# A five-layer graph GRU on one Trainium2 core: transposes of the state moved from TensorE to DMAs

## Chip, cores, metric

One core of a Trainium2 chip. The time is that of the device, in microseconds (us), from the first to the last instruction of one execution; the figure given for a kernel is the median of several executions. TensorE is called PE in the profile, VectorE DVE, ScalarE ACT, GpSimd POOL and SyncE SP.

## What is computed

There are 128 graphs of 128 nodes, with 128 numbers per node. The first half is a gated graph network of five layers, the second half an aggregation with a two-layer network behind it. Cut to what matters:

```python
h = relu(layernorm(x))
A = (adj != 0)
for l in range(5):
    m = einsum('bnd,de->bne', h, weight[l])
    agg = einsum('bij,bid->bjd', A, m)
    gi, gh = agg @ w_ih.T + b_ih, h @ w_hh.T + b_hh      # three gates of 128 each
    r, z = sigmoid(i_r + h_r), sigmoid(i_z + h_z)
    n = tanh(i_n + r * h_n)
    h = (1 - z) * n + z * h
x = x + h * nodemask[..., None]
h = relu(layernorm(x))
agg = epsilon * h + einsum('bnm,bmd->bnd', adj, h)
h = silu(rmsnorm(agg @ W1 + b1, rms_weight))             # 512 wide
x = x + h @ W2 + b2
```

## The kernel before

**Tiles.** Four graphs make one task: a tile of 128 partitions by 512 columns. There are 32 tasks, in 16 rounds of two. Two streams (s = 0 and 1) each take one task per round. Stream 1 runs half a task behind stream 0, that is 65 positions of a task's 130 (a layer has `STEP = 26` positions, a task has five layers). What follows the five layers (`tail`: residual, second layer norm, the wide network) and what comes ahead of them (`prepare`: load, first layer norm, first node tile) run beside the layers of the other tasks.

**Precision.** A float32 value is kept as a pair of float16 tiles, a high half (HI) and a low half (LO). So each product with a weight takes three matmuls of 512 columns (`gate`): HI by HI, LO weight by HI data, HI weight by LO data.

**Two layouts.** The gates need the state with features on the partitions (`state_parts`), the aggregation over neighbours needs it with nodes on the partitions (`node_parts`). Each layer but the first of a task thus has to transpose the two halves of the state. In this kernel PE does that: `turn` makes four transposes of 128x128 into a PSUM bank (HI into `b_x`, LO into `b_h`), and ACT copies the bank to `node_parts`. For the first layer it goes the other way: layer norm gives `first_node_parts`, PE turns both halves into `b_q` (`turn_state0`), and ACT copies them to `first_state_parts` in one instruction.

**One layer of a stream** is a chain. ACT writes the HI half of the new state (`state_hi`), POOL the LO half (`state_lo`). They are turned and copied. PE aggregates (`agg_of_hi`, `agg_of_lo`); ACT and then DVE split the result in halves (`agg_hi`, `agg_lo`). PE adds it to the r gate (`input_r`) and to the candidate (`input_n`). ACT takes the sigmoid of r; PE computes the z gate (`gate_z`, which reuses the bank of r and so waits for that sigmoid); DVE forms `reset_hn` and `npre`; ACT takes the sigmoid of z and then the tanh; DVE forms `z_state`, `mix` and the new state.

**Order.** Nothing is scheduled at run time. Every engine works through a queue of its own, written by `schedule` from two tables, `AT_LAYER` and `AT_TAIL`, that give each step a position. A position only says where a step stands in the queue of its engine against that engine's other steps; the engine waits there for whatever semaphores the step names, and all behind it wait too. SP's queue holds only the loads and stores of 256 KB tiles.

**PSUM** has eight banks: three for each stream (`b_rz`, `b_h`, `b_x`) and two for the tail (`b_p`, `b_q`).

## Time and profile before

| | us |
|---|---|
| median of 3 executions (1166.65 to 1167.39) | 1167.13 |
| the profiled execution, its own time | 1166.47 |
| its span | 1164.7 |
| PE busy | 1105.2 |
| DVE busy | 993.9 |
| ACT busy | 926.7 |
| POOL busy | 679.2 |

The profiled execution is 0.7 us shorter than the median, and its time is its span and 1.8 us around it. Busy time of PE counts overlapping instructions once; since matmuls are pipelined, the duration of a single one contains time in which the next one already streams. What a group of matmuls really takes of PE is read from the distance between the starts of groups.

### The profile page before, as it was taken

How to read it: one execution, taken by the hardware profiler on the slowest of the kernel's cores; microseconds unless marked ns; L12 is line 12 of the kernel's file. 1: busy time of each engine (PE TensorE's matmuls, PEld its weight loads, DVE VectorE, ACT ScalarE, POOL GpSimd, SP SyncE). 2: the span in 40 equal slices, each digit the busy share in tenths (PEclk: the TensorE clock that was granted, in tenths of full speed). 3: DMA queues.
4: the chain of work that ended last, by engine and by line, in shares of the span. 5: the costliest groups of instructions: out<-in, count | busy, mean ns of one | idle time of the engine just before them, and what ended most of it. 6: DMA issues, size and time to landing. Idle time of an engine off the chain costs nothing.

```text
span 1164.7 us, 24662 instructions
## 1 busy us (share of the span) xinstructions
PE 1105.2 (95%) x8530; PEld 668.9 (57%) x8530; DVE 993.9 (85%) x2105; ACT 926.7 (80%) x1705; POOL 679.2 (58%) x616
## 2 busy tenths in 40 slices
PE   6799999999999999999999999999999999999885
PEld 4345666655566655556665655566555556666553
DVE  5578988898998889899888989888898988889852
ACT  2568888888888888888888888888888888888852
POOL 1125556666555666655666665566666556666654
PEclk9899999999999999999999999999999999999986
DMA  4000110101111010111101011110101111010000
GB/s 102 18 19 19 38 37 19 36 18 36 36 36 36 18 37 18 36 36 36 36 18 36 18 36 36 36 36 18 36 18 36 36 36 36 18 41 6 19 19 19
DMA packets 72174, 35.59 MB, mean 31 GB/s; under 512 B 4176, under 2 KB 71888, under 8 KB 72144
## 3 DMA queue, kind: packets, MB, share of 16 engines
q1 hardware_dynamic: 72144, 35.21, 10.7%
q8 instruction: 17, 0.28, 0.1%
q14 instruction: 13, 0.11, 0.0%
HBM read 26.81 MB, written 8.39 MB: 30 GB/s over the span
## 4 chain that ended last, share of the span: by engine, by line
PE 42%; issue 19%; POOL 16%; DVE 13%; ACT 8%; POOLq 0%; DVEq 0%; DMA 0%; SPq 0%; ACTq 0%
PE b_rz L839 16%; POOL state_parts L405 6%; POOL active L427 5%; PE b_p L977 4%; PE b_h L839 4%; PE b_x L839 4%; PE b_x L856 3%; POOL ln_rstd L388 2%; DVE x L713 2%; DVE ln_stats L626 2%; PE b_q L935 2%; ACT node_parts L490 2%; PE b_h L849 2%; POOL x_b L414 1%; DVE agg_parts L665 1%
## 5 line engine op out<-in xcount | busy, mean ns | idle before, releaser
L839 PE MATMUL b_rz<-agg_parts,w_agg 128*128 128x512 f16 x960 | 267.3, 381 | 6.4 <-DVE agg_parts L665 2.7
L405 POOL TENSOR_TENSOR state_parts<-state,state_parts 128x512 f16<-128x512 f32 x160 | 189.7, 1186 | 142.7 <-ACT state_parts L513 141.9
L839 PE MATMUL b_rz<-state_parts,w_state 128*128 128x512 f16 x768 | 230.7, 382 | 0.7
L427 POOL TENSOR_TENSOR active<-normed,sigm 128x512 f32<-128x512 f32 x128 | 163.1, 1274 | 87.4 <-ACT sigm L536 87.4
L497 ACT ACTIVATE rgate<-b_rz,gate_bias 128x512 f32<-128x512 f32 x160 | 109.5, 684 | 59.6 <-PE b_rz L839 59.6
L839 PEld LDWEIGHTS b_rz<-agg_parts,w_agg 128*128 128x128 f16 x960 | 89.8, 100 | 115.0 <-DVE agg_parts L665 45.2
L431 POOL TENSOR_TENSOR active_parts<-active,active_parts 128x512 f16<-128x512 f32 x128 | 153.8, 1202 | 1.4 <-ACT active_parts L540 1.4
L502 ACT ACTIVATE b_rz<-b_rz,gate_bias 128x512 f32<-128x512 f32 x160 | 105.8, 661 | 45.4 <-PE b_rz L839 45.4
L665 DVE TENSOR_TENSOR agg_parts<-b_x,agg_parts 128x512 f16<-128x512 f32 x160 | 110.3, 689 | 28.1 <-ACT agg_parts L494 23.7
L494 ACT ACTIVATE agg_parts<-b_x 128x512 f16<-128x512 f32 x160 | 95.6, 597 | 47.1 <-PE b_x L856 46.9
L839 PE MATMUL b_x<-agg_parts,w_agg 128*128 128x512 f16 x480 | 130.4, 381 | 0.0
L671 DVE SCALAR_TENSOR_TENSOR reset_hn<-b_h,hn_bias,rgate 128x512 f32<-128x512 f32 x160 | 119.5, 747 | 6.9 <-ACT rgate L497 4.8
L513 ACT ACTIVATE state_parts<-state 128x512 f16<-128x512 f32 x160 | 100.7, 629 | 27.0 <-DVE state L697 25.9
L506 ACT ACTIVATE ncand<-npre,bih_in 128x512 f32<-128x512 f32 x160 | 114.4, 715 | 5.5 <-DVE npre L678 1.8
L685 DVE TENSOR_TENSOR b_h<-b_rz,state 128x512 f32<-128x512 f32 x128 | 88.3, 690 | 33.5 <-ACT b_rz L502 33.5
L697 DVE SCALAR_TENSOR_TENSOR state<-nmix,b_h 128x512 f32<-128x512 f32 x160 | 109.6, 685 | 4.5
L977 PEld LDWEIGHTS b_p<-w,active_parts 128*128 128x128 f16 x1536 | 97.5, 100 | 24.9 <-POOL active_parts L431 2.1
L977 PE MATMUL b_p<-w,active_parts 128*128 128x128 f16 x1536 | 109.2, 222 | 2.1 <-POOL active_parts L431 1.5
L839 PE MATMUL b_q<-sum_parts,w 128*128 128x512 f16 x384 | 106.9, 388 | 3.9 <-DVE normed L747 3.2
L691 DVE SCALAR_TENSOR_TENSOR nmix<-b_rz,ncand 128x512 f32<-128x512 f32 x160 | 109.8, 686 | 0.4 <-ACT ncand L506 0.4
L678 DVE TENSOR_TENSOR npre<-b_x,reset_hn 128x512 f32<-128x512 f32 x160 | 108.5, 678 | 1.3
L747 DVE SCALAR_TENSOR_TENSOR normed<-b_q,b_scaled,rms_rows 128x512 f32<-128x512 f32 x128 | 95.6, 747 | 13.5 <-PE b_q L839 8.4
(132 smaller groups left out, 2104.2 us busy)
## 6 DMA issues: line engine op xcount, KB each, us to landing
xin<-in_x_dram SPq DMA_DIRECT2D x32, 256.0 KB, 2.8
adj_in<-in_adj_dram SPq DMA_DIRECT2D x32, 256.0 KB, 2.9
xres<-in_x_dram SPq DMA_DIRECT2D x32, 256.0 KB, 3.2
out_dram<-xout SPq DMA_DIRECT2D x32, 256.0 KB, 2.4
w_in<-in_L_gnn_W_dram SPq DMA_DIRECT2D x2, 256.0 KB, 4.3
gru_in<-in_L_gnn_weight_dram SPq DMA_DIRECT2D x1, 320.0 KB, 3.4
rms_w_rows<-in_L_gnn_rms_weight_dram SPq DMA_DIRECT2D x1, 256.0 KB, 3.4
w_ih_in<-in_L_gnn_w_ih_dram SPq DMA_DIRECT2D x1, 192.0 KB, 2.8
```

The source lines that it names most:

```text
L405: pool.tensor_tensor(state_parts[s][:, LO, :], state[s][:, :], state_parts[s][:, HI, :], ALU.subtract).then_inc(h_lo[s], 1)
L427: pool.tensor_tensor(active[c][:, :], normed[c][:, :], sigm[c][:, :], ALU.mult)\
L431: pool.tensor_tensor(active_parts[c][:, LO, :], active[c][:, :], active_parts[c][:, HI, :], ALU.subtract).then_inc(active_lo, 1)
L497: act.activation(rgate[s][:, :], b_rz[s][:, :], ACT.Sigmoid, bias=gate_bias[:, RST:RST + 1], scale=1.0 / GATE_SCALE).then_inc(r_ready[s], 1)
L506: act.activation(ncand[s][:, :], npre[s][:, :], ACT.Tanh, bias=bih_in[:, NEW:NEW + 1], scale=1.0 / GATE_SCALE).then_inc(n_ready[s], 1)
L665: dve.tensor_tensor(agg_parts[s][:, LO, :], b_x[s][:, :], agg_parts[s][:, HI, :], ALU.subtract)\
L671: dve.scalar_tensor_tensor(out=reset_hn[s][:, :], in0=b_h[s][:, :], scalar=hn_bias[:, 0:1], in1=rgate[s][:, :], op0=ALU.add, op1=ALU.mult)\
L678: dve.tensor_tensor(npre[s][:, :], b_x[s][:, :], reset_hn[s][:, :], ALU.add)\
L691: dve.scalar_tensor_tensor(out=nmix[s][:, :], in0=zgate[s][:, :], scalar=-1.0, in1=ncand[s][:, :], op0=ALU.add, op1=ALU.mult).then_inc(nmi ...
L697: dve.scalar_tensor_tensor(out=state[s][:, :], in0=nmix[s][:, :], scalar=-STATE_SCALE, in1=zstate[s][:, :], op0=ALU.mult, op1=ALU.add)\
L839: ins = pe.matmul(out[:, :], w[:, wp, g * P:(g + 1) * P], parts[:, ap, :], start=(first and k == 0), stop=(last and k == len(which) - 1))
L977: ins = pe.matmul(b_p[:, g * P:(g + 1) * P], active_parts[c][:, part, g * P:(g + 1) * P], w2[:, wp, c, :], start=(c == 0 and part == HI an ...
```

## The change

PE's turns and ACT's copies behind them are gone. SP issues a transposing DMA from SBUF to SBUF for each half: `flip` for `state_parts` to `node_parts` (128 KB, two for each of the layers 1 to 4 of a task), `flip_first` for `first_node_parts` to `first_state_parts` (256 KB, one for each task). PE now computes `hidden_r` for both halves ahead of the aggregation and waits for the DMAs' semaphores. The banks stay three for each stream. Both tables have new positions throughout. SP's program is written out without a loop; the others keep theirs.

```diff
+            def flip(s, part, done):
+                return sp.dma_start_transpose(node_parts[s][:, part, :].rearrange("p (g d) -> p g d", g=GRAPHS),
+                                              state_parts[s][:, part, :]).then_inc(done, 16)
+
+            def flip_first(m):
+                sp.wait_ge(node0_ready, m + 1)
+                sp.dma_start_transpose(state0_parts[:, :, :].rearrange("p a (g d) -> p (a g) d", g=GRAPHS),
+                                       node0_parts[:, :, :].rearrange("p a c -> p (a c)"))\
+                    .then_inc(state0_parts_ready, 16)
+
             def layer(s, n, l, q):
-                pass
+                if at_layer(q, "flip_hi") and l < LAYERS - 1:
+                    sp.wait_ge(h_hi[s], LAYERS * n + l + 1)
+                    flip(s, HI, node_hi[s])
+                if at_layer(q, "flip_lo") and l < LAYERS - 1:
+                    sp.wait_ge(h_lo[s], LAYERS * n + l + 1)
+                    flip(s, LO, node_lo[s])
...
+                if at(q, "flip_first"):
+                    m = order(s, n)
+                    if m > 0:
+                        sp.wait_ge(z_done[1 - s], LAYERS * (n if s == 1 else n - 1) + 1)
+                        sp.wait_ge(state0_ready, m)
+                    flip_first(m)
...
-                if at_layer(q, "copy_hi") and l > 0:
-                    act.wait_ge(turned_hi[s], (LAYERS - 1) * n + l)
-                    act.activation(node_parts[s][:, HI, :], half_view(b_x[s])[:, HI, :], ACT.Copy)\
-                        .then_inc(node_hi[s], 1)
...
-                if at_layer(q, "turn_hi") and l > 0:
-                    pe.wait_ge(h_hi[s], k - 1)
-                    turn(b_x[s], state_parts[s], HI).then_inc(turned_hi[s], 1)
...
                     else:
-                        pe.wait_ge(node_hi[s], (LAYERS - 1) * n + l)
+                        pe.wait_ge(node_hi[s], 16 * ((LAYERS - 1) * n + l))
                     aggregate(b_x[s], nodes, HI, edges[s])
```

Two lines of the table, of DVE in a layer, before and now:

```diff
-    agg_lo=1, reset=7, add_input=10, z_state=13, mix=15, new_state=16, edges=8,
+    agg_lo=1, reset=6, add_input=9, z_state=12, mix=12, new_state=13, edges=7,
```

PE's queue in the middle of a task, one layer of stream 1 from its hidden r gate to its z gate. First the kernel before (`b_q<-sum_parts,w` are the wide network's chunks, which belong to a tail):

```order
L849 MATMUL b_x<-ident,state_parts 128x128 [waits h_hi1]
...
L839 MATMUL b_rz<-state_parts,w_state 128x512 x2
L849 MATMUL b_h<-ident,state_parts 128x128 [waits h_lo1]
...
L839 MATMUL b_q<-sum_parts,w 128x512 [waits normed_ready]
...
L839 MATMUL b_rz<-state_parts,w_state 128x512
L856 MATMUL b_x<-edges,node_parts 128x128 [waits node_hi1]
...
L856 MATMUL b_x<-edges,node_parts 128x128 [waits node_lo1]
...
L839 MATMUL b_rz<-agg_parts,w_agg 128x512 [waits agg_lo1]
L839 MATMUL b_x<-agg_parts,w_agg 128x512 x3
L839 MATMUL b_q<-sum_parts,w 128x512 [waits normed_ready]
...
L839 MATMUL b_rz<-state_parts,w_state 128x512 [waits r_ready1]
```

The same layer of stream 1 in the changed kernel:

```order
L839 MATMUL b_rz<-state_parts,w_state 128x512 [waits h_hi1]
L839 MATMUL b_rz<-state_parts,w_state 128x512
L839 MATMUL b_rz<-state_parts,w_state 128x512 [waits h_lo1]
L850 MATMUL b_x<-edges,node_parts 128x128 [waits node_hi1]
...
L850 MATMUL b_x<-edges,node_parts 128x128 [waits node_lo1]
...
L839 MATMUL b_h<-state_parts,w_state 128x512 x3
L839 MATMUL b_q<-sum_parts,w 128x512 [waits normed_ready]
...
L839 MATMUL b_rz<-agg_parts,w_agg 128x512 [waits agg_lo1]
L839 MATMUL b_x<-agg_parts,w_agg 128x512 x3
L839 MATMUL b_rz<-state_parts,w_state 128x512 [waits r_ready1]
```

The two turns are gone; nothing stands between the hidden r gate and the wait for the transposed halves any more, and the z gate follows the candidate's matmuls directly, where a chunk of the tail stood between them.

SP's queue for a little over half a round, in the changed kernel; before, only the four direct DMAs stood in it:

```order
L347 DMA_TRANSPOSE node_parts<-state_parts 128x4x128 [waits h_hi0]
L347 DMA_TRANSPOSE node_parts<-state_parts 128x4x128 [waits h_lo0]
L316 DMA xin<-in_x_dram 128x4x128 [waits norm_ready0]
L347 DMA_TRANSPOSE node_parts<-state_parts 128x4x128 [waits h_hi1]
L347 DMA_TRANSPOSE node_parts<-state_parts 128x4x128 [waits h_lo1]
L352 DMA_TRANSPOSE first_state_parts<-first_node_parts 128x8x128 [waits node0_ready,state0_ready,z_done1]
L347 DMA_TRANSPOSE node_parts<-state_parts 128x4x128 [waits h_hi1]
L347 DMA_TRANSPOSE node_parts<-state_parts 128x4x128 [waits h_lo1]
L319 DMA xres<-in_x_dram 128x4x128 [waits x1_ready]
L347 DMA_TRANSPOSE node_parts<-state_parts 128x4x128 [waits h_hi0]
L347 DMA_TRANSPOSE node_parts<-state_parts 128x4x128 [waits h_lo0]
```

Each flip stands behind a wait for its own half, and a load or a first flip stands between the flips of the two streams.

## Rows read from the trace of the kernel before

**Rows 1.** The page, busy time of each engine over the span.

```profile
PE 1105.2 (95%) x8530; PEld 668.9 (57%) x8530; DVE 993.9 (85%) x2105; ACT 926.7 (80%) x1705; POOL 679.2 (58%) x616
```

**Rows 2.** Busy time by stretches: PE, PEld, DVE, ACT, POOL, then clock, DMA.

```profile
500.00:570.00 70.00, 68.88 (x545) 42.38 (x544) 63.49 (x138) 59.49 (x112) 43.67 (x39) 1.00 0.11 31
700.00:770.00 70.00, 68.56 (x557) 42.36 (x556) 63.49 (x140) 58.92 (x111) 43.26 (x39) 1.00 0.11 30
...
1130.00:1165.00 35.00, 20.03 (x115) 13.13 (x115) 8.43 (x21) 9.91 (x20) 16.60 (x16) 0.62 0.05 16
```

**Rows 3.** ACT's copies of the first state, 420 to 794 us: count, first, last.

```profile
L480 ACT ACTIVATE first_state_parts<-b_q x12: 1015/1016/1017, 420.2 to 794.2; 128x1024 f16<-128x1024 f16 x12
```

**Rows 4.** Groups of instructions: turns and their copies (busy, mean ns).

```profile
L490 ACT ACTIVATE node_parts<-b_h 128x512 f16<-128x512 f16 x128 | 76.0, 593 | 3.4 <-PE b_h L849 2.0
...
L849 PE MATMUL b_h<-ident,state_parts 128*128 128x128 f16 x512 | 50.6, 222 | 5.6 <-POOL state_parts L405 5.5
...
L480 ACT ACTIVATE first_state_parts<-b_q 128x1024 f16<-128x1024 f16 x32 | 32.5, 1016 | 1.3 <-PE b_q L849 1.3
...
L849 PE MATMUL b_q<-ident,first_node_parts 128*128 128x128 f16 x256 | 19.6, 220 | 1.5 <-DVE adjT L657 1.5
```

**Rows 5.** Timeline, one layer of one stream: start, duration, engine, line, tiles.

```profile
509.37 1.30 POOL L405 TENSOR_TENSOR state_parts<-state,state_parts 128x512 f16<-128x512 f32 x1 [0.98 <-ACT state_parts L513]
...
509.78 0.81 PE L839 MATMUL b_rz<-agg_parts,w_agg 128*128 128x512 f16 x3
...
509.86 0.37 SPq L315 DMA_DIRECT2D xin<-in_x_dram  x1
...
510.43 0.39 PE L849 MATMUL b_x<-ident,state_parts 128*128 128x128 f16 x4
...
511.08 0.39 PE L849 MATMUL b_h<-ident,state_parts 128*128 128x128 f16 x4
...
511.69 0.60 ACT L490 ACTIVATE node_parts<-b_h 128x512 f16<-128x512 f16 x1
...
512.82 0.60 ACT L494 ACTIVATE agg_parts<-b_x 128x512 f16<-128x512 f32 x1
...
513.45 0.69 DVE L665 TENSOR_TENSOR agg_parts<-b_x,agg_parts 128x512 f16<-128x512 f32 x1
...
514.76 0.69 ACT L497 ACTIVATE rgate<-b_rz,gate_bias 128x512 f32<-128x512 f32 x1 [0.22 <-PE b_rz L839]
...
515.85 0.81 PE L839 MATMUL b_rz<-state_parts,w_state 128*128 128x512 f16 x3
...
517.35 0.66 ACT L502 ACTIVATE b_rz<-b_rz,gate_bias 128x512 f32<-128x512 f32 x1
...
520.17 0.71 ACT L506 ACTIVATE ncand<-npre,bih_in 128x512 f32<-128x512 f32 x1
...
520.92 0.69 DVE L691 SCALAR_TENSOR_TENSOR nmix<-b_rz,ncand 128x512 f32<-128x512 f32 x1
...
521.64 0.69 DVE L697 SCALAR_TENSOR_TENSOR state<-nmix,b_h 128x512 f32<-128x512 f32 x1
...
523.13 0.63 ACT L513 ACTIVATE state_parts<-state 128x512 f16<-128x512 f32 x1
...
523.84 1.16 POOL L405 TENSOR_TENSOR state_parts<-state,state_parts 128x512 f16<-128x512 f32 x1 [0.87 <-ACT state_parts L513]
```

**Rows 6.** DMA issues: count, KB each, median us from issue to landing.

```profile
xin<-in_x_dram SPq DMA_DIRECT2D x32, 256.0 KB, 2.8
...
xres<-in_x_dram SPq DMA_DIRECT2D x32, 256.0 KB, 3.2
out_dram<-xout SPq DMA_DIRECT2D x32, 256.0 KB, 2.4
...
bih_in<-in_L_gnn_b_ih_dram SPq DMA_DIRECT2D x1, 1.5 KB, 4.6
```

**Rows 7.** Timeline of SP near the start: its longest issue.

```profile
5.46 1.37 SPq L334 DMA_DIRECT2D bih_in<-in_L_gnn_b_ih_dram  x1
```

More of the change, by code:

```diff
@@ L287, in schedule @@
             round_of(1, first=True)
-            with eng.Fori(2, ROUNDS - 1) as i:
-                round_of(i)
+            if unrolled:
+                for i in range(2, ROUNDS - 1):
+                    round_of(i)
+            else:
+                with eng.Fori(2, ROUNDS - 1) as i:
+                    round_of(i)
             last = ROUNDS - 1
@@ L473, in node_hi0 @@
             def node_hi0(m):
+                if not (isinstance(m, int) and m == 0):
+                    act.wait_ge(state0_parts_ready, 16 * m)
                 act.wait_ge(norm_ready[0], GRAPHS * m + GRAPHS)
@@ L845, in _ @@
             ALL = OF_HI + OF_LO
-            def turn(bank, parts, part):
-                for g in range(GRAPHS):
-                    ins = pe.transpose(half_view(bank)[:, part, g * P:(g + 1) * P],
-                                       parts[:, part, g * P:(g + 1) * P], ident16[:, :])
-                return ins
             def aggregate(bank, nodes, part, graph_edges):
```

84 lines of the change are left out of this document (30 added, 54 removed).

## The prediction

> **What bounds the kernel now.** I read the page's busy times first, then the busy times of stretches, then the timeline of one layer, then the DMA issues. Over the whole span PE is busy 1105.2 of 1164.7 us and DVE 993.9 [rows 1]. In the steady part PE is busy 68.88 us of 70 (98%), DVE 63.49 (91%), ACT 59.49 (85%), POOL 43.67, and the granted clock is full [rows 2]; the second stretch says the same. So PE is the bound: it hardly waits. The length of a task comes from a step that each task has once, the copy of the first state: twelve of them lie between 420.2 and 794.2 us, (794.2 - 420.2) / 11 = 34.0 us per task, 68.0 us per round of two [rows 3]. Thus 32 tasks take 1088 us, and 77 us are start and end.
>
> The second thing to see is how long the chain of one layer is when nobody stands in its way. From the LO half being ready to the next LO half being ready, in the rows of one layer [rows 5]: 0.06 to the turn; turn to copy 511.69 - 511.08 = 0.61; copy 0.60; to the ACT half of the aggregate 512.82 - 512.29 = 0.53; to the DVE half 513.45 - 512.82 = 0.63; that one 0.69; to the sigmoid of r 514.76 - 514.14 = 0.62; sigmoid 0.69; about 0.14 until PE streams the z gate (an estimate: PE streamed other work there); z gate 517.35 - 515.85 = 1.50; sigmoid of z 0.66; tanh behind it 0.71; about 0.04; mix 521.64 - 520.92 = 0.72; new state 0.69; 0.08 and the HI half 0.63; 523.84 - 523.76 = 0.08 and the LO half 1.16. The sum is 10.84 us. In the rows the layer took 523.84 - 509.37 = 14.47 us: some 3.6 us of it the stream stood in queues behind the other stream and the tail. A round holds four such layers and one, at the change of task, that ends with the new state and goes on with the first state, which is there already: 0.06 for the wait, 0.65 for three matmuls of 512 columns (509.78 to 510.43), and the aggregate, some 8.4 us together. The chain of a round is 4 x 10.84 + 8.4 = 51.8 us against the 68.0 it takes. Before, the chain has 16 us of slack, DVE (63.49 / 70 x 68.0 = 61.7 us) has 6.3, PE (66.9) has 1.1.
>
> **The change part by part.**
>
> *PE loses the turns.* The page gives 50.6 us for the 128 turns into `b_h` and 19.6 us for the 32 turns of the first state [rows 4], but these durations overlap with what streams next. From starts [rows 5]: three matmuls of 512 columns take 0.65 us; from 510.43 to 511.08, a turn and two such matmuls, also 0.65, so a turn costs PE as much as one of them, 0.22 us. A task has eight turns and one of double size: 10 x 0.22 = 2.2 us, or 4.4 us a round. PE's floor is 66.9 - 4.4 = 62.5 us a round. Over 16 rounds that is 70 us, the most that PE can give back (the sum of the busy times would have promised some 120).
>
> *ACT loses the copies*: 8 x 0.59 + 1.02 = 5.7 us of a task [rows 4]. ACT was not the bound, so this is worth nothing by itself; it goes from 57.8 to 46.3 us a round and ACT's steps on the chain stand less in each other's way.
>
> *DVE and POOL* do the same work as before: 61.7 and 42.4 us a round. DVE is now 0.8 us below PE. That is the first reason why 4.4 us will not come back whole: in the 68 us of before a DVE that came late was made good, in 63 us it isn't, since each queue is fixed and holds work of two streams.
>
> *The chain gets the DMA.* The 0.06 + 0.61 + 0.60 = 1.27 us of turn and copy for the LO half are replaced by X, the time from the moment SP sees `h_lo` to the semaphore of the landed flip. A layer's chain is then 9.57 + X, a round's 4 x (9.57 + X) + 8.4 = 46.7 + 4X. The HI half is flipped while POOL still makes the LO half, so its DMA is off the chain as long as SP's issue takes under 1.2 us.
>
> *X* is not in this trace: it has no transposing DMA and none from SBUF to SBUF. The nearest rows are the 256 KB tiles: 2.4 us for the store, 2.8 and 3.2 for loads [rows 6]. A flip moves 128 KB, so it may be below: I take 2.0 us as the lower bound (2.4 less for half the bytes). Upper bound: the 1.5 KB in single numbers of 4 bytes, 4.6 us to land [rows 6] and 1.37 us of issue [rows 7], against 0.37 us for an ordinary load [rows 5]: a transfer in small pieces costs SP and the DMA engines more, and a transpose is one in small pieces. Between 2.0 and 4.6 I take 3.1 us, near the large tiles, since a half is laid out in rows of 1 KB on both sides. The chain is then 46.7 + 12.4 = 59.1 us a round (54.7 to 65.1 at the bounds).
>
> The Trainium skill, on page Advanced Engine Details and Errata, section X-Bar Transpose (TRN2), says that transposing DMAs are as fast as regular ones; with 2.0 us fixed and 436 GB/s from page DMA: Bandwidth & Descriptors, section Anatomy of one DMA (given there for GpSimd's path), a half would take an estimated 2.3 us and the chain 55.9 us. Nothing in this trace shows a transposing DMA, so the sum does not go by it.
>
> *SP's queue.* A round has 16 flips and two first flips of double size, beside eight loads and stores of about 0.4 us. At 1 us of issue (between 0.37 and 1.37) SP is busy some 23 of 63 us. What stands behind a wait there: behind the flip of one stream stand the other stream's flips, half a layer later, so a late half of stream 0 holds up stream 1 only if it is over 5 us late. The first flip goes behind the LO flip of the second layer, several us ahead of the other stream's next task, and POOL's join of the first state is queued at the same place, with the tail's low halves behind it. I cost this at nothing; if X were 3 us longer, POOL's join would stand there, and the tail's projections would be late next.
>
> *The new tables.* The z gate now stands directly behind the candidate [order of PE]. From the end of `input_r` the sigmoid of r needs 0.04 + 0.69 + 0.14 = 0.87 us and the candidate covers 0.65: 0.22 us of idle PE in most layers, up to 2.2 us a round, where before a chunk filled it. PE is idle again in front of the aggregate where the flip is late. Both fit in the slack that the floor leaves only in part.
>
> **The sum.** Three limits lie close together: PE 62.5, DVE 61.7, chain 59.1 us. Before, the one near limit (PE, 66.9) was missed by 1.1 us, with the next at 6.3. With three within 3.4 us I expect to miss the highest by 2.8 us, of which the idle time in front of the z gate is the largest part that I can name: 65.3 us a round. Over 16 rounds: 16 x (65.3 - 68.0) = -43 us. At the start and the end one stream runs alone for about five layers, four flips, and there the chain is all: 4 x (3.1 - 1.27) = +7 us. From the profiled execution's 1166.5 us: 1166.5 - 43 + 7 = 1130.5, and with the 0.7 us by which the median lies above it 1131. I forecast 1130 us, 3% faster.
>
> **Rivals.**
>
> *All of PE's share comes back* (0.10). For it: the chain has 3.4 us of slack at X = 3.1, more at 2.3, and ACT is relieved. Against it: DVE at 98% of a PE-bound round. Round 63.2 us: 1167 - 77 + 7 = 1097 us.
>
> *DVE and the order take the gain* (0.14). DVE's queue mixes both streams and the tail, with 91% busy already [rows 2]. If DVE keeps the 9% of idle time that it has now in a third of its measure, the round is 61.7 / 0.93 = 66.3 us, and with the idle PE in front of the z gates not hidden behind it 67.0: 1167 - 16 + 7 = 1158 us.
>
> *The flip is slow, and the chain of layers becomes the bound* (0.24). This is the case on the other side. The round is 46.7 + 4X and 1.1 us of the missing that was there before. With the ends, it breaks even where 16 x (4X - 20.2) + 4 x (X - 1.27) = 0, at X = 4.8 us. That is just over the 4.6 us of the small pieces. At X = 6 us, if a transpose is issued or moved in pieces yet smaller, the round is 71.8 us: 1167 + 61 + 19 = 1247 us. SP alone would be the bound only from (63 - 3.4) / 20 = 3.0 us of issue on. For it: the one row with small pieces; against it: the three rows of tiles and 11% DMA load. Page Advanced Engine Details and Errata of the Trainium skill, section DGE: Hardware vs Software, calls the transpose efficiency of the hardware path (SP's) the worse of the two; it gives no figure and no run here shows it.
>
> *PE's clock falls* (0.04). At the end, where PE is busy 20.03 of 35 us, the granted clock is 0.62 of full, near the lower of its two levels (1.2 GHz of 2.4) [rows 2]. If idle time between matmuls brought that into the steady part, PE's 62.5 us would be longer by up to half again, far over 1200. Against it: PE stays above 93% busy.
>
> The rest, 0.48, is the forecast, with a range of its own of 1105 to 1150.
>
> **How the numbers follow.** A measurement of this kernel tells a change of 0.2%, 2.3 us. Faster: the forecast 0.48, the first rival 0.10, and 0.09 of the second: 0.67. Same: 0.03 of the second and 0.02 of a flip with X near 4.8: 0.05. Slower: 0.22 of the slow flip, 0.04 of the clock, 0.02 of the second: 0.28. The range reaches from the first rival, 1097, to a flip of X = 5.1 us: 46.7 + 20.4 + 1.1 = 68.2, so 1167 + 3 + 15 = 1185. Above it lies 0.15, below it 0.04.
>
> **What would show it.** In the profile after: no L849 turns and no copies; PE some 985 to 1040 us busy; DVE above 93% in the steady part; a round of 65 us, to be read from the copies or joins of the first state; the flips' time from issue to landing between 2 and 4.6 us; idle PE in front of the z gate by the sigmoid of r and in front of the aggregate by a DMA. Wrong if the flips take over 4.8 us, if SP's issues of a flip are over 1.2 us (then the HI flip delays the LO flip), or if waits for `node_lo` are the largest idle time of PE.

## The result, and the profile after

| | us |
|---|---|
| before, median of 5 executions (1166.22 to 1167.39) | 1167.13 |
| after, median of 5 executions (1172.44 to 1182.13) | 1175.94 |
| ratio, 95% interval | 1.0082 (1.005 to 1.0114) |
| the profiled execution of after, its own time | 1182.13 |
| its span | 1180.3 |

The change makes the kernel slower by 0.8%, where 3% faster was forecast. The profiled execution of after is the longest of the five, so it shows 15.7 us more than the profiled one of before (1182.13 - 1166.47), where the medians differ by 8.8. So some 7 us of what the trace of after shows are not in the median.

The page of after, busy time of each engine, beside [rows 1]:

```profile
PE 1069.6 (91%) x7250; PEld 585.3 (50%) x7250; DVE 1013.5 (86%) x2105; ACT 773.9 (66%) x1417; POOL 682.0 (58%) x616
```

PE lost 35.6 us of busy time and ACT 152.8. Both are less than the busy time of the removed groups, 120.3 us on PE (50.6 + 50.1 + 19.6) and 183.9 on ACT (76.0 + 75.4 + 32.5). DVE has the same 2105 instructions and is busy 19.6 us longer. The stretches of [rows 2], in after (columns as there):

```profile
500.00:570.00 70.00, 66.37 (x473) 36.86 (x472) 64.50 (x133) 49.91 (x92) 44.33 (x40) 1.00 0.29 67
700.00:770.00 70.00, 65.91 (x458) 36.01 (x458) 64.50 (x133) 49.21 (x91) 43.84 (x40) 1.00 0.30 68
1130.00:1165.00 35.00, 23.61 (x132) 14.64 (x132) 15.35 (x32) 13.31 (x26) 16.36 (x15) 0.73 0.06 15
```

The clock is full in the steady part. PE now waits 3.63 us of 70 where it waited 1.12, DVE is a little busier, ACT has much idle time. No engine is full.

The length of a task shows where the time went. A step that each task has once, in the same place of its first layer in both kernels, is DVE's product of z and the first state. First the timeline of before, at the starts of tasks 2, 4, 6, 7, 31 and 32:

```profile
57.63 0.70 DVE L685 TENSOR_TENSOR b_h<-b_rz,first_state 128x512 f32<-128x512 f32 x1
...
124.13 0.68 DVE L685 TENSOR_TENSOR b_h<-b_rz,first_state 128x512 f32<-128x512 f32 x1
...
192.13 0.68 DVE L685 TENSOR_TENSOR b_h<-b_rz,first_state 128x512 f32<-128x512 f32 x1
226.14 0.68 DVE L685 TENSOR_TENSOR b_h<-b_rz,first_state 128x512 f32<-128x512 f32 x1
...
1042.06 0.69 DVE L685 TENSOR_TENSOR b_h<-b_rz,first_state 128x512 f32<-128x512 f32 x1
1075.21 0.69 DVE L685 TENSOR_TENSOR b_h<-b_rz,first_state 128x512 f32<-128x512 f32 x1
```

The same tasks in the timeline of after:

```profile
63.68 0.70 DVE L699 TENSOR_TENSOR b_h<-b_rz,first_state 128x512 f32<-128x512 f32 x1 [0.75 <-ACT b_rz L518]
...
131.35 0.70 DVE L699 TENSOR_TENSOR b_h<-b_rz,first_state 128x512 f32<-128x512 f32 x1 [0.34 <-ACT b_rz L518]
...
199.31 0.70 DVE L699 TENSOR_TENSOR b_h<-b_rz,first_state 128x512 f32<-128x512 f32 x1 [0.34 <-ACT b_rz L518]
235.80 0.70 DVE L699 TENSOR_TENSOR b_h<-b_rz,first_state 128x512 f32<-128x512 f32 x1 [0.45 <-ACT b_rz L518]
...
1050.96 0.70 DVE L699 TENSOR_TENSOR b_h<-b_rz,first_state 128x512 f32<-128x512 f32 x1 [0.34 <-ACT b_rz L518]
1085.69 0.70 DVE L699 TENSOR_TENSOR b_h<-b_rz,first_state 128x512 f32<-128x512 f32 x1 [0.34 <-ACT b_rz L518]
```

Task 2 starts 6.0 us later than before, task 4 7.2, task 6 still 7.2. Between tasks 6 and 7 after needs 36.49 us against 34.01: 2.5 us more, once. From task 7 to 31 before needs 815.92 us and after 815.16: 33.97 us a task against 34.00, so the steady part gained 0.8 us in all. The last task starts 1.6 us later still, and from there to the end of the span before has 1164.7 - 1075.21 = 89.5 us, after 94.6: 5.1 more. The sum is 7.2 + 2.5 - 0.8 + 1.6 + 5.1 = 15.6 us, the difference of the spans.

The DMA issues of after (median us from issue to landing), the length of an issue, and SP's queue for half a round:

```profile
node_parts<-state_parts SPq DMA_TRANSPOSE x256, 2.5
...
first_state_parts<-first_node_parts SPq DMA_TRANSPOSE x32, 3.1
```

The same group by its instructions on SP (duration of an issue in ns, min/median/max):

```profile
L347 SPq DMA_TRANSPOSE node_parts<-state_parts x256: 1188/1197/1921, 32.8 to 1134.7; - x128
```

```profile
511.05 2.50 SPq L347 DMA_TRANSPOSE node_parts<-state_parts  x2
513.65 0.54 SPq L322 DMA_DIRECT2D adj_in<-in_adj_dram  x1
514.23 0.51 SPq L375 DMA_DIRECT2D out_dram<-xout  x1
517.71 2.68 SPq L347 DMA_TRANSPOSE node_parts<-state_parts  x2
520.43 0.58 SPq L316 DMA_DIRECT2D xin<-in_x_dram  x1
```

A flip lands 2.5 us after its issue begins, and an issue takes SP 1.20 us. The 2.50 us of two together hold 0.1 us between them, in which SP sees the semaphore of the LO half. What PE waits for, over the whole run (us in total, times, longest us), its own queue first, then its weight loads:

```profile
PE b_rz L839 <- DVE agg_parts L679: 39.3, 66, 1.0
PE b_x L850 <- DMA node_parts<-state_parts: 14.2, 16, 2.1
```

```profile
PEld b_rz L839 <- DVE agg_parts L679: 99.3, 129, 1.4
PEld b_rz L839 <- ACT rgate L513: 43.2, 71, 0.6
```

From 250 to 1030 us alone, the steady part, the list begins with this row, and no wait for a flip is in it:

```profile
PE b_rz L839 <- DVE agg_parts L679: 26.6, 46, 0.7
```

So PE waits for the flips only ahead of 250 us and behind 1030 us, and the largest wait is for the LO half of the aggregate, which DVE makes. In before, PE's own list of that stretch has no wait for it. PE's weight loads do wait for it there, in before and then in after:

```profile
PEld b_rz L839 <- DVE agg_parts L665: 28.2, 114, 0.6
```

```profile
PEld b_rz L839 <- DVE agg_parts L679: 70.3, 92, 1.2
```

One such place in the timeline of after (the tail and POOL left out):

```profile
522.61 0.68 DVE L699 TENSOR_TENSOR b_h<-b_rz,state 128x512 f32<-128x512 f32 x1
...
523.21 0.67 DVE L705 SCALAR_TENSOR_TENSOR nmix<-b_rz,ncand 128x512 f32<-128x512 f32 x1
523.26 0.58 ACT L510 ACTIVATE agg_parts<-b_x 128x512 f16<-128x512 f32 x1
...
523.91 0.69 DVE L711 SCALAR_TENSOR_TENSOR state<-nmix,b_h 128x512 f32<-128x512 f32 x1
523.93 0.59 PE L839 MATMUL b_rz<-agg_parts,w_agg 128*128 128x512 f16 x2
524.52 0.68 DVE L679 TENSOR_TENSOR agg_parts<-b_x,agg_parts 128x512 f16<-128x512 f32 x1
...
525.26 0.39 PE L839 MATMUL b_rz<-agg_parts,w_agg 128*128 128x512 f16 x1 [0.73 <-DVE agg_parts L679]
```

ACT's HI half is done at 523.84, but DVE still has `z_state`, `mix` and the new state of the other stream in its queue, and PE stands for 0.73 us. In before the same step followed ACT's at once: 513.45 behind 512.82 + 0.60 [rows 5]. The tables say why. The streams are 65 positions apart, 13 modulo a layer's 26, so `agg_lo=1` of one stream is position 14 of the other. The mix and the new state were at 15 and 16, behind it; now they are at 12 and 13, ahead of it. The new state comes earlier, which makes the room for the flip, and the LO aggregate of the other stream comes later.

The flips of the first state take part in none of this. POOL waits for them (46.0 us in the steady part, 23 times), but the chain that ended last holds neither a DMA nor a POOL instruction between 500 and 570 us. It does hold DVE's normalising, 1.98 us at 517.54, to which the experiments come back.

### The profile page after: what moved, and what is told of

Same layout as the page of the kernel before. It is cut to its first block, busy times and chain, and to the rows that moved or that the text cites. A ratio compares the mean times of both kernels' runs of the same rounds, so it can differ in the third digit from the quotient of the medians.

```text
span 1180.3 us, 21800 instructions
## 1 busy us (share of the span) xinstructions
PE 1069.6 (91%) x7250; PEld 585.3 (50%) x7250; DVE 1013.5 (86%) x2105; ACT 773.9 (66%) x1417; POOL 682.0 (58%) x616
## 2 busy tenths in 40 slices
DMA packets 245229, 77.54 MB, mean 66 GB/s; under 512 B 177232, under 2 KB 244944, under 8 KB 245200
## 4 chain that ended last, share of the span: by engine, by line
PE 33%; DVE 28%; ACT 17%; issue 11%; DMA 2%; POOL 2%; DVEq 0%; SPq 0%; POOLq 0%
PE b_rz L839 18%; DVE nmix L705 5%; ACT rgate L513 5%; PE b_p L967 5%; DVE ln_out L654 4%; DVE agg_parts L679 4%; ACT ln_out L539 3%; DVE b_h L699 3%; DVE state L711 3%; DVE npre L692 3%; PE b_x L850 2%; DMA node_parts<-state_parts 2%; ACT ncand L522 2%; ACT b_rz L518 2%; PE b_x L839 2%
## 5 line engine op out<-in xcount | busy, mean ns | idle before, releaser
L839 PE MATMUL b_rz<-agg_parts,w_agg 128*128 128x512 f16 x960 | 279.2, 384 | 44.1 <-DVE agg_parts L679 39.3
L431 POOL TENSOR_TENSOR state_parts<-state,state_parts 128x512 f16<-128x512 f32 x160 | 185.4, 1159 | 153.0 <-ACT state_parts L529 152.9
L453 POOL TENSOR_TENSOR active<-normed,sigm 128x512 f32<-128x512 f32 x128 | 177.7, 1389 | 90.9 <-ACT sigm L552 90.9
L839 PE MATMUL b_rz<-state_parts,w_state 128*128 128x512 f16 x768 | 210.7, 383 | 13.1 <-ACT state_parts L529 7.0
L839 PEld LDWEIGHTS b_rz<-agg_parts,w_agg 128*128 128x128 f16 x960 | 88.8, 98 | 205.0 <-DVE agg_parts L679 99.3
L457 POOL TENSOR_TENSOR active_parts<-active,active_parts 128x512 f16<-128x512 f32 x128 | 148.5, 1161 | 28.2 <-ACT active_parts L556 28.2
L414 POOL TENSOR_TENSOR ln_rstd<-ln_var,minus_half 128x4 f32<-128x4 f32 x64 | 65.1, 1018 | 123.3 <-ACT ln_var L492 123.2
L679 DVE TENSOR_TENSOR agg_parts<-b_x,agg_parts 128x512 f16<-128x512 f32 x160 | 109.3, 683 | 19.6 <-ACT agg_parts L510 19.6
L839 PEld LDWEIGHTS b_rz<-state_parts,w_state 128*128 128x128 f16 x768 | 70.9, 98 | 102.0 <-ACT rgate L513 23.3
L839 PE MATMUL b_h<-state_parts,w_state 128*128 128x512 f16 x384 | 106.5, 387 | 0.0
L967 PE MATMUL b_p<-w,active_parts 128*128 128x128 f16 x1536 | 104.1, 223 | 1.5 <-POOL active_parts L457 1.5
```

The costliest lines, as they stand in the source:

```text
L431: pool.tensor_tensor(state_parts[s][:, LO, :], state[s][:, :], state_parts[s][:, HI, :], ALU.subtract).then_inc(h_lo[s], 1)
L453: pool.tensor_tensor(active[c][:, :], normed[c][:, :], sigm[c][:, :], ALU.mult)\
L457: pool.tensor_tensor(active_parts[c][:, LO, :], active[c][:, :], active_parts[c][:, HI, :], ALU.subtract).then_inc(active_lo, 1)
L679: dve.tensor_tensor(agg_parts[s][:, LO, :], b_x[s][:, :], agg_parts[s][:, HI, :], ALU.subtract)\
L839: ins = pe.matmul(out[:, :], w[:, wp, g * P:(g + 1) * P], parts[:, ap, :], start=(first and k == 0), stop=(last and k == len(which) - 1))
L967: ins = pe.matmul(b_p[:, g * P:(g + 1) * P], active_parts[c][:, part, g * P:(g + 1) * P], w2[:, wp, c, :], start=(c == 0 and part == HI an ...
```

## The experiments

In the expectations, theory A says that the written order of the steps loses what the turns gave back. Its rivals are the latency of the DMAs, the amount of DVE's work, and the contention of DVE with POOL. "Task" is the mean distance of the first-state steps in the steady part. Each ratio is to the kernel before, timed on the same chip. Results first:

| run | us | ratio (95%) | task, us |
|---|---|---|---|
| e1_no_flips | 1160.98 | 0.9947 (0.9931 to 0.9964) | 33.93 |
| e2_old_order_no_turns | 1130.86 | 0.9692 (0.9676 to 0.9708) | 33.01 |
| e3_old_order_flips | 1289.4 | 1.1043 (1.1021 to 1.1065) | 37.6 |
| e5_dve_less | 1162.41 | 0.9964 (0.9953 to 0.9976) | 33.46 |
| c1_copies | 1169.28 | 1.002 (1.001 to 1.0029) | 33.92 |
| c2_copies_other_order | 1173.69 | 1.0058 (1.0042 to 1.0075) | 34.14 |
| c3_hi_copies_old_order | 1156.59 | 0.991 (0.9893 to 0.9926) | 33.63 |
| c4_double_copies | 1185.06 | 1.0158 (1.0141 to 1.0175) | 34.2 |
| d1_edges_early | 1169.04 | 1.0019 (1.0009 to 1.0028) | 33.91 |
| d2_copies_tuned | 1164.48 | 0.9982 (0.9969 to 0.9994) | 33.56 |
| d3_before_tuned | 1159.77 | 0.9938 (0.9921 to 0.9955) | 33.73 |
| d4_halved_pool | 1171.89 | 1.0045 (1.0028 to 1.0061) | 33.95 |
| f1_agg_first | 1173.9 | 1.0057 (1.0038 to 1.0075) | 34.03 |
| f2_tuned_no_copies | 1150.98 | 0.9872 (0.9854 to 0.9889) | 33.60 |

### Is it the DMA or the order?

**e1_no_flips**: the changed kernel without its layer flips; PE aggregates the untransposed state.

```diff
-                    flip(s, HI, node_hi[s])
...
-                    flip(s, LO, node_lo[s])
...
-                nodes = node0_parts if l == 0 else node_parts[s]
+                nodes = node0_parts if l == 0 else state_parts[s]
...
-                        pe.wait_ge(node_hi[s], 16 * ((LAYERS - 1) * n + l))
```

> The changed kernel without the flips of layers 1 to 4: PE aggregates from state_parts itself, untransposed, as soon as the low half is there (part of the computation left out: the transposition). SP keeps the first flip, loads and stores. Theory A (the order written in the tables closes a loop of PE, DVE and ACT work with no DMA in it, 33.96 us a task): the steady task stays at 33.9 to 34.0 us; only the 2.3 us of a late flip and some 5 to 10 us at the start and end go, 1162 to 1170 us. Rival B (the 2.5 us of the flip on the chain of each layer hold the round up): the round loses a good part of 4 x 2.5 us, 64 us or less, total below 1115 us.

**e2_old_order_no_turns**: the kernel before, with its tables, without turns and copies of the layers; PE aggregates the untransposed state here too.

```diff
-                    turn(b_x[s], state_parts[s], HI).then_inc(turned_hi[s], 1)
...
-                nodes = node0_parts if l == 0 else node_parts[s]
+                nodes = node0_parts if l == 0 else state_parts[s]
```

> The kernel before with its own tables, without PE's turns and ACT's copies of layers 1 to 4: PE aggregates from state_parts untransposed (that part is left out); the first state is still turned by PE. Removes 8 x 0.22 us of PE a task, 3.5 us a round, and 9.5 us of ACT. Theory A says the old order was bound by PE's own work (98% busy), so it gives most of it back: task 32.3 to 32.8 us, total 1110 to 1130 us. If DVE's amount of work (rival C, 91% busy before) is the wall whatever the order, the task stays above 33.5 us, total above 1150 us.

**e3_old_order_flips**: both halves flipped as in the change, with PE, DVE, ACT and POOL at the positions of the tables of before. SP's loads, stores and flips stand at the positions of the change.

```diff
-                    turn(b_x[s], state_parts[s], HI).then_inc(turned_hi[s], 1)
...
+                    flip(s, HI, node_hi[s])
...
+                    flip(s, LO, node_lo[s])
```

> The flips of layers 1 to 4 by SP, in the old tables (all steps of PE, ACT, DVE and POOL where they stood before, SP's loads and stores where the changed kernel has them); the first state is still turned by PE. Theory A (the new order is what loses the gain, not the DMA): task 32.5 to 33.3 us, total 1120 to 1145 us, that is faster than both kernels. Rival B (the flip's 2.5 us on the chain): task at 34 us or more, total 1165 to 1200 us.

Without the flips the changed order has a task of 33.93 us, with them 33.97: in the steady part the DMAs cost 0.04 us a task, and all the rest of the 15 us between e1 and after lies at the ends and in the one late flip. e2 has no transit either, and a little more work than e1, since PE still turns the first state and ACT copies it; it runs a task in 33.01. So the new order by itself costs 0.92 us a task, 29 us over 32 tasks, with whatever collisions it brings about. That e1 keeps the first flip does not explain it: as in after, the chain of e1 between 500 and 570 us has no DMA and no POOL instruction in it. e2 itself gave back less than expected (32.3 to 32.8 us a task): without the turns even the old order is held up by more than PE's work. The waits of PE in e1 and then in e2, 250 to 1030 us (columns as above):

```profile
PE b_rz L833 <- DVE agg_parts L673: 26.6, 46, 0.7
```

```profile
PE b_rz L831 <- DVE agg_parts L657: 12.0, 24, 0.5
```

But the old order can't take the flips. e3 was expected to be the best and is the worst, 37.6 us a task and 1289 us, beyond even the 1200 us of the rival that put the flip on the chain. In it PE waits for flips, HI and LO, in nearly every layer; first its row of waits, then one place of its timeline:

```profile
PE b_x L863 <- DMA node_parts<-state_parts: 148.8, 186, 1.6
```

```profile
554.01 0.40 PE L863 MATMUL b_x<-edges,node_parts 128*128 128x128 f16 x4 [0.98 <-DMA node_parts<-state_parts]
554.44 0.60 ACT L501 ACTIVATE agg_parts<-b_x 128x512 f16<-128x512 f32 x1 [1.53 <-PE b_x L863]
```

There the aggregate of the LO half stands next in PE's queue, and PE stops for 0.98 us. Theory A as I had it, that the old order would run 1120 to 1145 us with flips, falls; what stands is narrower. The new order covers a flip, the old one uses PE's freed time, and they are not the same order.

### Is it DVE's work, or its collisions with POOL?

One group of DVE grew by more than its 19.6 us, from 35.5 us busy to 61.8. The normalise instructions in before and then in after (duration in ns: min/median/max, first and last start):

```profile
L640 DVE TENSOR_SCALAR ln_out<-xin,ln_mean_var,ln_rstd x128: 337/341/346, 13.1 to 1053.2; 128x128 f32<-128x128 f32 x128
```

```profile
L654 DVE TENSOR_SCALAR ln_out<-xin,ln_mean_var,ln_rstd x128: 332/339/1267, 13.9 to 1063.4; 128x128 f32<-128x128 f32 x128
```

The timeline of after shows what stretches them; start, duration, engine, line, operation and tiles:

```profile
517.54 1.98 DVE L654 TENSOR_SCALAR ln_out<-xin,ln_mean_var,ln_rstd 128x128 f32<-128x128 f32 x4
...
518.01 1.16 POOL L431 TENSOR_TENSOR state_parts<-state,state_parts 128x512 f16<-128x512 f32 x1
```

Four of them last 1.98 us while POOL's long instruction runs. Five runs bear on this.

**e5_dve_less**: one normalise instruction for all four graphs, with the numbers of the first.

```diff
-                for g in range(GRAPHS):
-                    dve.tensor_scalar(ln_out[0][:, g, :], xin[:, g, :], ln_mean_var[0][:, g, 0:1],
+                dve.tensor_scalar(ln_out[0][:, :, :], xin[:, :, :], ln_mean_var[0][:, 0, 0:1],
```

> The changed kernel with the first layer norm's four normalising instructions of DVE made into one over all four graphs, with the first graph's mean and deviation for all (that part is computed wrongly); DVE has some 0.8 us less a task, at the place where the repeating chain runs through it. Theory A with DVE's stretch on the loop: the task falls by 0.4 to 0.8 us, to 33.2 to 33.6, total 1150 to 1163 us. If the loop did not hang on DVE there (flip or PE bound): task 33.96 us, total within 3 us of the changed kernel.

It gained 0.5 us a task, as theory A had it. It takes away both work and collisions (its median instruction is 537 ns), so it shows that these instructions are on the path, not which of the two counts.

**c1_copies** is the basis of what follows: the changed kernel with ordinary DMAs of the same sizes in place of the transposing ones, so that the transposition is left out.

```diff
-                return sp.dma_start_transpose(node_parts[s][:, part, :].rearrange("p (g d) -> p g d", g=GRAPHS),
+                return sp.dma_start(node_parts[s][:, part, :],
                                               state_parts[s][:, part, :]).then_inc(done, 16)
```

> The changed kernel with each of its 288 transposing DMAs replaced by an ordinary DMA of the same bytes from SBUF to SBUF, in the same place of SP's queue (the transposition is left out). A control for the next three: SP's issue should fall from 1.20 to about 0.5 us, landing 2.2 to 2.8 us. Theory A (the loop of the new order has no DMA in it): steady task 33.9 to 34.0 us as with the transposes, total 1160 to 1172 us. Rival B (the DMA on the chain): the shorter SP issue would shorten the task, below 33.7 us.

Its copies land in 2.0 us against 2.5, its task is the same within 0.05 us. So most of the 6.7 us that it is shorter than after lie outside the steady part.

**d4_halved_pool**: c1_copies with POOL's instruction cut in two.

```diff
-                    pool.tensor_tensor(state_parts[s][:, LO, :], state[s][:, :], state_parts[s][:, HI, :],
-                                       ALU.subtract).then_inc(h_lo[s], 1)
+                    for c in (0, 256):
+                        ins = pool.tensor_tensor(state_parts[s][:, LO, c:c + 256], state[s][:, c:c + 256],
+                                                 state_parts[s][:, HI, c:c + 256], ALU.subtract)
```

> c1_copies with POOL's LO half of the state made by two instructions of 256 columns instead of one of 512. Transposition is left out as in c1_copies. If a DVE instruction that meets a POOL one is held until that one POOL instruction is over: the longest normalise instruction falls from about 1.2 us to 0.6 to 0.95 us, and their mean from 541 to 400 to 500 ns. If it only runs slower while both read SBUF, or if what holds it is something else that POOL waits for, the longest stays at 1.1 us or more. POOL's step itself becomes about 0.1 us longer on the chain, so the task stays within 0.3 us of 33.92 and the total at 1160 to 1180.

The normalise instructions of c1_copies and of d4_halved_pool:

```profile
L654 DVE TENSOR_SCALAR ln_out<-xin,ln_mean_var,ln_rstd x128: 333/338/1241, 13.2 to 1056.6; 128x128 f32<-128x128 f32 x128
```

```profile
L656 DVE TENSOR_SCALAR ln_out<-xin,ln_mean_var,ln_rstd x128: 334/342/753, 13.1 to 1056.5; 128x128 f32<-128x128 f32 x128
```

The longest falls from 1241 to 753 ns when POOL's instruction falls from 1160 to 671: a DVE instruction is held no longer than one POOL instruction lasts. The Trainium skill, page SBUF — State Buffer, section Who interferes with whom, says that the two engines share a port pair and that one of them has it exclusively for the length of an instruction; the trace agrees (338 ns alone, at most 1241 beside 1160 ns of POOL, at most 753 beside a half of 671). The mean fell only from 541 to 515 ns, less than expected, and the task stayed at 33.95. So the run tells how long a collision lasts, but it hardly removed any.

**d1_edges_early**: c1_copies, one number of DVE's row in `AT_LAYER`.

```diff
-    agg_lo=1, reset=6, add_input=9, z_state=12, mix=12, new_state=13, edges=7,
+    agg_lo=1, reset=6, add_input=9, z_state=12, mix=12, new_state=13, edges=1,
```

> The kernel with plain copies in the changed order (c1_copies: task 33.92 us, 1169.3 us) with one number of the DVE table changed: the comparison that makes the next task's edges (786 ns, once per task, in the task's last layer) stands ahead of the layer's reset instead of behind it. DVE has the same work. Transposition is left out here as there. Theory A (the written order of the steps loses what the turns gave back; no engine's amount of work and no DMA is the wall): one step moved out of the chain's way is worth up to its own length, 0.5 us a task at best; task 33.3 to 33.7 us, total 1150 to 1164. Theory C (the amount of DVE's work is the wall): DVE's work is the same, so the task stays within 0.1 us of 33.92 and the total within 4 us of 1169.3.

The group of `edges` in c1_copies and in d1 (busy us, mean ns):

```profile
L666 DVE TENSOR_SCALAR edges<-adj_in 128x512 f16<-128x512 f32 x32 | 25.1, 786 | 0.0
```

```profile
L666 DVE TENSOR_SCALAR edges<-adj_in 128x512 f16<-128x512 f32 x32 | 14.3, 447 | 0.0
```

One collision went away, 10.8 us of DVE's busy time with it, and the task did not move (33.92 to 33.91). A miss for theory A's 33.3 to 33.7, and evidence that busy time of DVE is not by itself what sets the task. This group is not on the chain of c1_copies between 500 and 570 us, while the normalise group is; the run says nothing of that one.

**c2_copies_other_order**: c1_copies with both tables replaced by ones found by replaying the queues without collisions. Of DVE's row:

```diff
-    agg_lo=1, reset=6, add_input=9, z_state=12, mix=12, new_state=13, edges=7,
+    agg_lo=2, reset=5, add_input=9, z_state=11, mix=13, new_state=14, edges=9,
```

> The same ordinary DMAs in place of the transposes, and other positions in both tables, found by going through the queues with the durations of the changed kernel's trace and 2.6 us for a DMA. Work, DMAs and banks as in the first of these kernels. Theory A (the written order, not the DMA or the amount of work, loses the gain): task 32.9 to 33.4 us, total 1130 to 1148 us. Rival C (DVE's amount of work is the wall): task at 33.8 us or more, total within 5 us of the first of these kernels.

A clear miss, 34.14 us a task where 32.9 to 33.4 was expected. Three of its DVE groups are stretched: normalise 536 ns, the first node parts 1214 (675 in after), `edges` 1153. The next search counted the collisions.

**d2_copies_tuned**: the same replay with collisions, again all positions free. Of DVE's and PE's rows:

```diff
-    input_r=7, input_n=10, gate_z=11,
+    input_r=5, input_n=6, gate_z=10,
...
-    agg_lo=1, reset=6, add_input=9, z_state=12, mix=12, new_state=13, edges=7,
+    agg_lo=0, reset=7, add_input=10, z_state=12, mix=12, new_state=13, edges=10,
```

> c1_copies again with the same work on every engine and the same DMAs, but other positions in both tables, looked for so that DVE's normalise instructions and POOL's long ones rarely run at once. Transposition is left out as in c1_copies. Theory A with the DVE-POOL collisions as part of it: the lengthened normalise group falls from 541 ns towards the 341 of before, the task to 32.4 to 33.2 us, the total to 1120 to 1145, below both kernels. Theory C (DVE's amount of work or the copies are the wall): task 33.8 us or more, total over 1163. A result between, 33.2 to 33.8, would say that an order gives back only part of PE's share.

Its normalise group is back at 346 ns and `edges` at 416, its task 33.56: 0.36 us better than c1, and far from the 32.4 to 33.2 expected. It is the band "only part of PE's share". All positions moved at once here, so how much of the 0.36 us belongs to the collisions is not shown; it is not the whole of what went missing.

### Which wait is it?

**f1_agg_first**: c1_copies with PE's most awaited step moved ahead of the other stream's new state.

```diff
-    agg_lo=1, reset=6, add_input=9, z_state=12, mix=12, new_state=13, edges=7,
+    agg_lo=0, reset=6, add_input=9, z_state=12, mix=12, new_state=13, edges=7,
```

> c1_copies (task 33.92 us, 1169.3 us) with one number of the DVE table changed: the LO half of the aggregate (the step that PE waits for longest, 39.3 us over the changed kernel) stands ahead of the other stream's new state instead of behind it. Same work, same DMAs; transposition is left out as there. If DVE's fixed order is what keeps PE waiting in the new tables: PE's wait for that step falls from 39 us (1.2 us a task) by at least half, the task to 33.2 to 33.8 us, the total to 1152 to 1166. If one waiting step only hands its place to the other chain (the new state comes 0.7 us later): the wait for it falls but another grows, and the task stays within 0.15 us of 33.92, the total at 1163 to 1174.

PE's waits in c1_copies and then in f1:

```profile
PE b_rz L839 <- DVE agg_parts L679: 42.0, 66, 2.3
...
PE b_q L839 <- DVE normed L761: 5.0, 5, 1.5
```

```profile
PE b_rz L839 <- DVE agg_parts L679: 27.3, 36, 2.3
PE b_rz L839 <- ACT rgate L513: 13.5, 17, 0.8
PE b_q L839 <- DVE normed L761: 9.7, 18, 1.5
```

14.7 us of that wait went, 13.5 + 4.7 us came at the sigmoid of r and at the tail's chunks, and the kernel was 4.6 us slower. The wait was handed on, as the second theory had it. The one number moved the collisions too: the normalise group fell from 541 to 443 ns, `edges` rose from 786 to 1019.

**f2_tuned_no_copies**: the tables of d2, without any transit, as in e1.

> The tables of d2_copies_tuned (task 33.58 us, 1164.5 us) without any DMA between the state and the aggregate, as in e1_no_flips: PE aggregates the untransposed state, which is left out of the computation here. It has exactly the work of e2_old_order_no_turns, which ran a task in 33.00 us. If the landing of the copies (2.1 us) is what the tuned order still pays for: task 32.6 to 33.2 us, total 1120 to 1142. If the fixed order of the steps, not the copies, holds the tuned kernel: task 33.3 to 33.6 us, total 1145 to 1158.

33.60 us a task, the same as with the copies (33.56). In the same stretch as above d2 waits 8.7 us for copies and 7.9 for the LO aggregate, f2 never for a copy and 18.4 us for the aggregate: where one wait is taken out, PE meets DVE's instead. f2 and e2 also have the same collisions, 346 and 341 ns in the normalise group and 890 and 896 in `edges`. So even the better one of the orders made for flips costs 0.59 us a task (33.60 against 33.01) with neither a transit nor more collisions in it. The 0.33 us between e1 and f2 came by shorter normalise instructions (541 to 346 ns), by better places, or by both; no run parts them.

### What the DMAs cost, and two kernels that are faster

**c4_double_copies**: c1_copies with each half's DMA issued twice, the second into a spare tile.

> The first of these kernels with every DMA of a half preceded by one more of the same half into a spare tile. With about 0.5 us of issue each, both halves land some 0.5 to 0.8 us later. Theory A with some slack of the new order for its DMAs: steady task rises by under 0.3 us, total within 15 us of the first of these kernels. If the DMA were on the loop, four layers a task with 0.6 us each: task 36 us or more, total above 1230 us.

The task grew by 0.3 us, 9 us in all, and the total by 15.8, about the expected bound of 15; the landing stayed at 2.1 us. SP's queue and the DMA engines have room. That transposing DMAs doubled would do the same wasn't tried.

**c3_hi_copies_old_order**: the kernel before with only the HI half by an ordinary DMA (its transposition left out), the LO half turned by PE as before. SP's loads and stores stand at the positions of the change.

```diff
-                    turn(b_x[s], state_parts[s], HI).then_inc(turned_hi[s], 1)
...
+                    flip(s, HI, node_hi[s])
```

> The kernel before with its own tables; only the HI half goes by an ordinary DMA (untransposed); PE turns the LO half and the first state as before. The HI DMA lands about 2.5 us after the HI half is there, the LO half by POOL, PE and ACT as late. PE loses four turns of 0.22 us a task. Theory A: no long wait in front of the aggregate such as both halves had in the old order (37.5 us a task), task 33.2 to 34.6 us, total 1140 to 1180 us. Rival (any DMA costs the old order its time): above 36 us a task.

33.63 us a task and 0.9% faster than before: the HI half has POOL's 1.16 us and more as cover [rows 5], so its turns can go without a new order. With transposing DMAs it wasn't tried.

**d3_before_tuned**: the kernel before, complete, with other positions found by the same replay with collisions. Of DVE's row:

```diff
-    agg_lo=1, reset=7, add_input=10, z_state=13, mix=15, new_state=16, edges=8,
+    agg_lo=0, reset=6, add_input=8, z_state=10, mix=14, new_state=15, edges=18,
```

> The kernel before, complete, turns and copies on PE and ACT and all, with other positions in both tables (its loads and stores where they were). If the length of a task before was PE's amount of work (rows of the steady part: PE 98% busy), no order can give more than the 2% of idle time: task 33.4 to 33.9 us, total 1148 to 1164. If PE's busy time there held waits that overlap it, more is possible: below 1148. If the order before was already the best: 1165 to 1169. Rival: new collisions of DVE and POOL as in the first table that was looked for without them (c2_copies_other_order): over 1170.

A stretch of it, columns as in [rows 2]:

```profile
500.00:636.00 136.00, 135.05 (x1069) 81.56 (x1068) 124.44 (x262) 115.50 (x215) 88.13 (x78) 1.00 0.11 32
```

PE is busy 99.3% of the time and the task takes 33.73 us. This complete kernel beats both, by 0.6% and 1.4%. By PE's busy time an order could give less than 1% more while the turns are on PE; that is no proof of a floor, since busy time may hold waits, as the next section says.

## Why the prediction was wrong, step by step

- **PE loses the turns, 4.4 us a round**: PE's busy time fell by only 2.5 us a round in the steady part (68.88 / 70 x 68.0 = 66.9 to 66.37 / 70 x 67.94 = 64.4). The columns no longer streamed are those counted, 2.2 us a task; but PE stops more often now. The last matmul ahead of each stop counts with its full 0.38 us where a streamed one takes 0.22. That would make some 2 us a round of what looks like busy a wait (an estimate, 4.4 - 2.5; no run isolates it). Even e2, with no transit and the old order, got back only 2.0 us a round (68.0 - 66.0).
- **The flip, X = 3.1 us**: 2.5 us, inside its bounds, though it does move in small pieces (packets under 512 B went from 4176 to 177232). The chain of a round is then 46.7 + 10 = 56.7 us, so it has 11 us of slack and is no limit. The rival of a slow flip didn't happen, and waits for `node_lo` are not the largest idle time of PE (14.2 us with `node_hi`, none of it between 250 and 1030 us). The first flip is 3.1 us.
- **SP's queue**: an issue is 1.20 us, right at the 1.2 that I named as the point where the HI flip delays the LO flip. Costed at nothing, it is nothing in the steady part. Once, between tasks 6 and 7, a LO flip took 4.18 us in the chain of waits, and that is most of the 2.5 us there. Right behind it SP issued a first flip, whose issue took 2.22 us where the next ones took 1.24; why both were slow is open.
- **DVE, "the same work as before"**: its instructions are the same, its time isn't. The new order puts the normalise instructions of each task beside a long POOL one (mean 341 to 544 ns, 0.8 us a task), and they are on the chain. What that costs the task is open: with it gone, and all positions moved, the task is 0.36 (c1 to d2) and 0.33 us (e1 to f2) shorter; d1 shortened a group off the chain, and d4 hardly changed this one.
- **The new tables**: the wait in front of the z gate is there, 43.2 us of weight loads waiting for `rgate` (15.0 before), 2.7 us a round (forecast up to 2.2 us of idle PE). The larger one I did not name: the wait for the LO half of the aggregate, 39.3 us on PE and 99.3 on its loads (2.7 and 45.2 before), since DVE's queue now has the other stream's mix and new state ahead of it. The two lines of the table in front of the prediction hold it: `agg_lo=1` beside `mix` and `new_state` moved from 15 and 16 to 12 and 13.
- **The sum is the step that failed**: "With three within 3.4 us I expect to miss the highest by 2.8 us". The round is 67.94 us and misses PE's 62.5 by 5.4. The 2.8 was my choice, made from the nearness of three limits, without walking the new queues of PE and DVE side by side for one layer of both streams. e1 against e2 measured what the order takes of it without any flip: 1.84 us a round. e2 itself, in the old order, gave back 2.0 of the some 3.5 us a round that its removed turns were worth, so part is lost in the old order too; by what was not isolated.
- **The ends, +7 us**: they cost 7.2 + 1.6 + 5.1 = 13.9. The count of four flips was right: one stream is alone for two layers at the start (its new states in before at 31.58 and 54.85, in after at 31.47 and 58.96) and for two at the end (1103.80 and 1129.18, in after 1118.97 and 1145.90). These four layers are 5.8 us longer, near 4 x (2.5 - 1.27) = 4.9. What I left out is the other 8.1 us, where both streams run but the pipeline is not yet full or already empties. e1, which has no flips, reaches task 4 at 122.5 us where after needs 131.4, and from the first-state step of its last task to the end it takes 87.6 us against 94.6, so the flips cost there too. Why two streams cover them in the steady part and not here was not isolated.
- **The range**: 1175.94 us lies inside the stated 1097 to 1185, but only because the slow flip stretched the range to 1185. That mechanism did not happen; that the time fell inside is luck.

Of the rivals, "DVE and the order take the gain" is what happened, with 67.9 instead of its 67.0 us a round and the ends doubled; I gave it 0.14. Its sum holds a slip: a third of the 9% of idle time is 3%, which gives 61.7 / 0.97 = 63.6 us a round and not the 66.3 of 61.7 / 0.93. So it came near the measured round partly by luck. Its reason, DVE kept from being busy by its fixed queue, is shown as far as this: the order makes the difference (e1, e2), one wait removed comes back as another (f1), and an order for flips still costs 0.59 us a task where neither DMAs nor more collisions are in it (f2, e2). Which single property of an order would combine the cover for a flip with e2's 33.0 us stays open; no order found here has both.

## What to carry to other kernels

When work leaves the bounding engine but the chain gets a latency that needs another order, price the new order by itself: walk the new queues of the bound engine and of the one it waits for through one layer, and take the floor from streamed columns, not from busy time. Moving only the half that already has cover (c3) kept the order and was faster than moving both, with ordinary DMAs in place of transposing ones; before adding any hardware path, try what an order alone still gives (d3, 0.6%, complete). A latency hidden in the steady part shows again where a stream runs alone or the pipeline fills and empties, at the start and at the end.

## What the runs showed of the hardware

- A DVE tensor_scalar of 128x128 numbers between SBUF tiles takes 339 ns alone and up to 1267 when it meets a long POOL instruction; with POOL's work in two instructions the longest was 753 ns (d4). POOL's `active` group is longer as well, a mean of 1389 ns in after against 1274 in before; which instruction it met is not shown.
- A transposing DMA of 128 KB from SBUF to SBUF lands in 2.5 us (2.4 in e3) and takes SP 1.20 us to issue; an ordinary one of the same size lands in 2.0 and takes 0.47 to issue (c1). A transposing one of 256 KB lands in 3.1, an ordinary one in 2.3.
- 256 more copies of 128 KB, issued between the others on the same queue, changed the median landing from 2.0 to 2.1 us.
